# A third score bank and a copied maximum bank in a blockwise attention

### Which function is being tuned?

```python
q = _lowrank(xh, Uq, Vq, bq)
k = _lowrank(xh, Uk, Vk, bk)
v = _lowrank(xh, Uv, Vv, bv)
scores = jnp.einsum('bqhd,bkhd->bhqk', q, k) / DH ** 0.5
attn = jax.nn.softmax(scores, axis=-1)
out = jnp.einsum('bhqk,bkhd->bqhd', attn, v)
```

### Which lines change?

The bank of `ps_misc` becomes a third score bank, and `score_banks` works out at build time which of three banks each score tile takes. For cycles 3 and 4 of a unit the third bank is lent to the closing of the unit before. The sums of the two raw chunks move from cycles 14 and 0 to cycle 3, beside GpSimd's sum; the two groups of transposes move from cycles 4 and 6 to cycles 3 and 4. TensorE now issues both scores of a pair together, and waits for each bank's last reader only.

In the maxima, VectorE reduces three of the four banks from PSUM and the fourth from `max_copy` in SBUF, where ScalarE copies it once a cycle, after the fourth exp. TensorE may write the four banks again when the reduce of three and the copy are both done. ScalarE waits, before it overwrites a raw chunk, for the closing that reads it.

```diff
@@ -1195,10 +1195,33 @@
 RAW_CHUNKS = (13, 15)
 DMA_PAIRS = ((3, 4), (5, 6), (7, 8), (9, 10), (11, 12))
 DMA_BEFORE_ADD = (2, 2, 3, 4, 5)
-CLOSE_Z_IN = 3
-TURN_Z_IN = 4
-TURN_O_IN = 6
+CLOSE_IN = 3
+NORM_IN = 4
 TURN_MAX_IN = 13
+RINGS = 3
+
+
+def score_banks(tiles, per_cyc):
+
+
+
+    users = [w for j in range(tiles) for w in ((j, "m") if j == TURN_MAX_IN * per_cyc + 1 else (j,))]
+    order, last, laps = list(range(RINGS)), {}, []
+    for lap in range(3):
+        bank, after = {}, {}
+        for w in users:
+            if w == CLOSE_IN * per_cyc + 2:
+                after["z"] = last.get(RINGS - 1)
+                last[RINGS - 1] = ("z", lap)
+                order.remove(RINGS - 1)
+            if w == (NORM_IN + 1) * per_cyc + 2:
+                order.insert(0, RINGS - 1)
+            k = order.pop(0)
+            order.append(k)
+            bank[w], after[w], last[k] = k, last.get(k), (w, lap)
+        laps.append((bank, {w: (x[0], lap - x[1]) for w, x in after.items() if x}))
+    assert laps[1] == laps[2] and laps[0][0] == laps[1][0]
+    return laps[1]
 
 
...
+        max_copy = sb("max_copy", [P, 2, 512])
-        ps_s = psum("ps_s", [P, 2, UQ])
+        ps_s = psum("ps_s", [P, RINGS, UQ])
         ps_acc = psum("ps_acc", [P, UQ])
-        ps_misc = psum("ps_misc", [P, 512])
+
+        ps_close = ps_s[:, RINGS - 1]
 
...
-                nc.vector.reduce_max(part_max[:, :, t, c], ps_max[:], AX.X).then_inc(part_max_done, 1)
+                nc.vector.reduce_max(part_max[:, 0:HG - 1, t, c], ps_max[:, 0:HG - 1], AX.X).then_inc(three_max_done, 1)
+                dve.wait_ge(max_copied, unit * FOURS + n + 1)
+                nc.vector.reduce_max(part_max[:, HG - 1:HG, t, c], max_copy[:, n % 2:n % 2 + 1], AX.X).then_inc(part_max_done, 1)
                 if n == FOURS - 1:
+                    dve.wait_ge(three_max_done, unit * FOURS + FOURS)
                     dve.wait_ge(part_max_done, unit * FOURS + FOURS)
...
                 for un in range(BU):
                     unit = b * BU + un
                     carry = un > 0 or not first_batch
                     for i in range(NCYC):
+                        if carry and i == CLOSE_IN:
+                            invert(unit - 1)
+                        if carry and i == NORM_IN:
+                            normalize(unit - 1, un)
                         ahead = un + 1 + (i + MAX_LEAD) // FOURS
                         if ahead < BU or not last:
                             part_max_of(unit + ahead - un, (i + MAX_LEAD) % FOURS)
-                        if carry and i == TURN_Z_IN:
-
-                            invert(unit - 1)
-                        if carry and i == TURN_O_IN:
-                            normalize(unit - 1, un)
...
+            def copy_max(unit, n, first_unit=False):
+
+                act.wait_ge(max_scores, unit * FOURS + n + 1)
+                if n >= 2 or not first_unit:
+                    act.wait_ge(part_max_done, unit * FOURS + n - 1)
+                nc.scalar.copy(max_copy[:, n % 2], ps_max[:, HG - 1]).then_inc(max_copied, 1)
+
...
+            for n in range(FOURS):
+                copy_max(0, n, first_unit=True)
+            row_of_max(0, BANK["m"], first_unit=True)
+            for n in range(MAX_LEAD):
+                copy_max(1, n)
 
...
+                        if k in RAW_CHUNKS and before:
+                            act.wait_ge(z_done, unit)
...
-                        nc.scalar.activation(probs[:, c % RING, h], ps_s[:, j % 2], ACT.Exp, scale=SCALE
+                        nc.scalar.activation(probs[:, c % RING, h], ps_s[:, BANK[j]], ACT.Exp, scale=SCALE
                                              ).then_inc(exp_done, 1)
                         if carry and j == 1:
                             copy_acc(unit)
-                        if carry and j == CLOSE_Z_IN * PER_CYC + 3:
+                        if carry and j == CLOSE_IN * PER_CYC + 1:
                             copy_z(unit)
-                        if j == TURN_MAX_IN * PER_CYC and (un + 1 < BU or not last):
-                            row_of_max(unit + 1, 1)
+                        if j == TURN_MAX_IN * PER_CYC + 1 and (un + 1 < BU or not last):
+                            row_of_max(unit + 1, BANK["m"])
+                        if h == HG - 1:
+                            ahead = un + 1 + (c + MAX_LEAD) // FOURS
+                            if ahead < BU or not last:
+                                copy_max(unit + ahead - un, (c + MAX_LEAD) % FOURS)
...
-                    pe.wait_ge(part_max_done, unit * FOURS + n)
+                    pe.wait_ge(three_max_done, unit * FOURS + n)
+                    pe.wait_ge(max_copied, unit * FOURS + n)
...
-                        if c in RAW_CHUNKS:
-                            if c == RAW_CHUNKS[0] and carry:
-
-                                pe.wait_ge(o_done, n)
+                        last.then_inc(pv_done, 1)
+
+                    def close_z(n, k):
+
+                        if k == (un - 1) % BU:
+                            after_last("z")
+                        for c in RAW_CHUNKS:
                             for h in range(HG):
-                                last = nc.tensor.matmul(ps_misc[h * DH:(h + 1) * DH, :], ones[:, 0:DH],
-                                                        probs[:, c % RING, h], start=(c == RAW_CHUNKS[0]), stop=False)
-                        last.then_inc(pv_done, 1)
-
-                    def close_z(n, k):
-
+                                nc.tensor.matmul(ps_close[h * DH:(h + 1) * DH, :], ones[:, 0:DH], probs[:, c % RING, h],
+                                                 start=(c == RAW_CHUNKS[0]), stop=False)
                         pe.wait_ge(pool_added, n * ADDS + ADDS)
                         for h in range(HG):
-                            last = nc.tensor.matmul(ps_misc[h * DH:(h + 1) * DH, :], ones[:, 0:DH],
+                            last = nc.tensor.matmul(ps_close[h * DH:(h + 1) * DH, :], ones[:, 0:DH],
                                                     pool_sum[:, k % 2, h], start=False, stop=True)
                         last.then_inc(z_done, 1)
 
...
+                    def after_last(w):
+
+                        x, before = AFTER[w]
+                        if x == "m" and before == 0 and not turns:
+                            x, before = AFTER["m"]
+                        if x == "z" and not carry:
+                            x, before = AFTER["z"]
+                        if before and not carry:
+                            if BANK[w] == BANK["m"]:
+                                pe.wait_ge(max_row_done, 1)
+                        elif x == "z":
+                            pe.wait_ge(o_done, unit)
+                        elif x == "m":
+                            pe.wait_ge(max_row_done, unit + 2 - before)
+                        else:
+                            pe.wait_ge(exp_done, (unit - before) * TILES + x + 1)
 
                     def score(j):
                         c, h = divmod(j, HG)
                         rows = slice(0, LAST_ROW[h])
-                        nc.tensor.matmul(ps_s[:, j % 2], ks[rows, g, h, c * P:(c + 1) * P], qs[rows, un % NQB, h, :],
+                        after_last(j)
+                        nc.tensor.matmul(ps_s[:, BANK[j]], ks[rows, g, h, c * P:(c + 1) * P], qs[rows, un % NQB, h, :],
                                          start=True, stop=True).then_inc(scores, 1)
...
                     for i in range(NCYC):
-                        turning = i == TURN_MAX_IN and (un + 1 < BU or not last)
                         j = i * PER_CYC
-
-                        if i > 0 or carry:
-                            pe.wait_ge(exp_done, unit * TILES + j - 1)
                         score(j)
-                        if i > 0 or carry:
+                        score(j + 1)
+                        if i == TURN_MAX_IN and turns:
+                            after_last("m")
+                            turn_max(unit + 1, BANK["m"])
+                        if i > 0:
                             pe.wait_ge(exp_done, unit * TILES + j)
-                        if turning:
-
-                            turn_max(unit + 1, 1)
-                        else:
-                            if i == 0 and not carry:
-                                pe.wait_ge(max_row_done, 1)
-                            score(j + 1)
-                        if i > 0:
                             pv(unit, un, i - 1)
                         elif carry:
+                            pe.wait_ge(exp_done, unit * TILES)
                             pv(unit - 1, (un - 1) % BU, NC - 1)
-                        if carry and i == CLOSE_Z_IN:
-                            close_z(unit - 1, un - 1)
-                        if turning:
-                            pe.wait_ge(max_row_done, unit + 2)
-                            score(j + 1)
-                        for n in range(2, PER_CYC):
-
```

(47 more changed lines are left out.)

### What did one profiled run look like?

The page is one execution under the profiler, slowest core; times in us unless marked ns, Lnnn a source line. Parts: engine busy times, 40 slices in busy tenths (PEclk is TensorE's granted clock), DMA queues, the critical chain, the costliest instruction groups (busy, mean ns, idle before and its releaser), DMA issues. The chain is left out here.

```text
span 4926.1 us, 68711 instructions
## 1 busy us (share of the span) xinstructions
PE 3955.4 (80%) x21202; PEld 1529.9 (31%) x21202; DVE 3260.9 (66%) x3752; ACT 2829.5 (57%) x5585; POOL 2797.8 (57%) x966
## 2 busy tenths in 40 slices
PE   0157486599999999999999999999999999920176
PEld 0134354133333333333333333333333333300133
DVE  8744465677777767767776776776677777549644
ACT  4143364366666666666666666666666666634043
POOL 0011000377777777777777777778777777843111
PEclk9999788699999999999999999999999999965588
DMA  6200599557567665756756575675667666467200
GB/s 222 96 9 5 182 344 327 112 108 162 124 143 157 129 145 116 161 122 137 160 126 142 123 161 123 135 160 124 138 129 157 132 137 126 90 193 247 78 2 8
DMA packets 316561, 676.11 MB, mean 137 GB/s; under 512 B 24780, under 2 KB 208608, under 8 KB 268832
## 3 DMA queue, kind: packets, MB, share of 16 engines
q0 software_dynamic: 48000, 340.81, 34.1%
q1 hardware_dynamic: 234624, 297.04, 21.1%
q10 hardware_dynamic: 33568, 33.69, 2.0%
HBM read 198.90 MB, written 136.48 MB: 68 GB/s over the span
## 5 line engine op out<-in xcount | busy, mean ns | idle before, releaser
L1448 DVE TENSOR_REDUCE at_part_max<-at_ps_max 128x4 f32<-128x2048 f32 x1024 | 2347.9, 2293 | 1020.0 <-PE at_ps_max L1575 1019.1
L1547 ACT ACTIVATE at_probs<-at_ps_s 128x512 f32<-128x512 f32 x4096 | 2234.3, 596 | 1042.8 <-PE at_ps_s L1644 988.3
L1428 POOL TENSOR_TENSOR at_pool_sum<-at_pool_sum,at_probs 128x2048 f32<-128x2048 f32 x448 | 2056.9, 4591 | 302.4 <-DMA at_probs<-at_probs 289.1
L1644 PE MATMUL at_ps_s<-at_qs,at_ks 97*128 97x512 f32 (+1 forms) x4096 | 1715.2, 471 | 71.0 <-ACT at_probs L1547 36.3
L1644 PEld LDWEIGHTS at_ps_s<-at_qs,at_ks 97*128 97x128 f32 (+1 forms) x4096 | 681.9, 188 | 1495.0 <-ACT at_probs L1547 1205.9
L1608 PE MATMUL at_ps_acc<-at_probs,at_v 128*32 128x512 f32 x8192 | 1095.8, 607 | 0.9 <-ACT at_probs L1547 0.9
L1575 PE MATMUL at_ps_max<-at_ks,at_qs 32*128 32x512 f32 x4096 | 524.8, 500 | 90.0 <-DVE at_part_max L1448 43.3
L1405 POOL DMA_DIRECT2D at_probs<-at_probs x320 | 282.4, 882 | 483.9 <-PE at_ps_acc L1608 457.9
L1428 POOL TENSOR_TENSOR at_pool_sum<-at_probs 128x2048 f32<-128x2048 f32 x64 | 292.5, 4570 | 95.6 <-ACT at_probs L1547 95.6
L1575 PEld LDWEIGHTS at_ps_max<-at_ks,at_qs 32*128 32x128 f32 x4096 | 197.9, 183 | 444.0 <-DVE at_part_max L1448 297.1
L238 PE MATMUL s_pt<-s_ident,s_sall 128*128 128x128 f32 x2 | 0.9, 447 | 360.2 <-DVE s_sall L205 360.2
(11 more groups left out here) (193 smaller groups left out, 2466.2 us busy)
## 6 DMA issues: line engine op xcount, KB each, us to landing
at_probs<-at_probs POOLq DMA_DIRECT2D x320, 1024.0 KB, 7.4
qk_parts<-pr_hi SPq DMA_DIRECT2D x32, 1024.0 KB, 6.1
qk_parts<-pr_lo SPq DMA_DIRECT2D x32, 1024.0 KB, 6.1
at_qs<-qk_parts SPq DMA_DIRECT2D x320, 64.0 KB, 2.0
at_ks<-qk_parts SPq DMA_DIRECT2D x80, 256.0 KB
s_x<-in_x SPq DMA_DIRECT2D x16, 1024.0 KB, 7.8
after_ffn<-s_y ACTq DMA_DIRECT2D x16, 1024.0 KB, 8.5
pr_x<-after_ffn SPq DMA_DIRECT2D x8, 2048.0 KB
```

The source lines that it names most:

```text
L1428: nc.gpsimd.tensor_tensor(acc, a, probs[:, c % RING], ALU.add).then_inc(pool_added, 1)
L1448: nc.vector.reduce_max(part_max[:, :, t, c], ps_max[:], AX.X).then_inc(part_max_done, 1)
L1547: nc.scalar.activation(probs[:, c % RING, h], ps_s[:, j % 2], ACT.Exp, scale=SCALE).then_inc(exp_done, 1)
L1644: nc.tensor.matmul(ps_s[:, j % 2], ks[rows, g, h, c * P:(c + 1) * P], qs[rows, un % NQB, h, :], start=True, stop=True).then_inc(scores, 1)
```

### How fast was the old version?

| | before |
|---|---|
| median of three runs | 4926.08 us |
| profiled execution, its own time | 4928.43 us |
| its span | 4926.1 us |
| PE / DVE / ACT / POOL busy, share of the span | 80% / 66% / 57% / 57% |
| granted TensorE clock, mean of the span | 0.931 |
| granted clock, 1000 to 3900 us | 0.99 to 1.00 |
| the 1024 reduces of the maxima (L1448), busy, and idle before them | 2347.9 us, 1020.0 us |
| the 4096 exps (L1547), busy, and idle before them | 2234.3 us, 1042.8 us |
| the 512 GpSimd additions (L1428), busy, and idle before them | 2349.4 us, 398.0 us |

### Faster or slower?

The kernel now needs 1.7% less time.

The changed kernel took 4840.15 us in the median (4836.76 to 4852.13, four runs) against 4926.15 us before: a ratio of 0.9828, 95% interval 0.9812 to 0.9844, 86 us off. That is on the side that was forecast and within the range of 4670 to 4870 us, but it is less than half of the 175 us that the sum gave.

The account below looks back on a forecast made before the run. The prediction took two 3.1 us loops, the maxima and TensorE's order, to bound the plain attention cycle. A mean cycle of 3.0 to 3.15 us against 3.29 gave about 175 us off 4926: 4750 us, between 4670 and 4870.

Parts of the forecast that it names:

- the 175 us that the sum gave: Attention: mean cycle from 3.29 us to 3.0 to 3.15, taken as 0.17 us times 1024, about 175 us off.
- are moved, not removed, so they save nothing: Closing of a unit: its sums and transposes are only moved to other cycles, a saving of nothing.
- has room: GpSimd, busy 2349.4 us, could be slowed by VectorE's new reduce from SBUF, but was said to have room.
- The two loops: Plain attention cycle: maxima 3.08 us and TensorE's order 3.1 us both bound it; to fall to about 2.5 and 2.85.
- a handing over: Maxima's loop: 0.24 us from the reduce's end until TensorE writes the banks again, counted in its 3.08 us.
- About 2.85 us for TensorE and 2.86 for ScalarE: New attention cycle: TensorE about 2.85 us with both pairs at 0.66; ScalarE 2.86, four exps of 2.27 plus a copy.
- the forecast of 2.4: Maxima: VectorE's total stays near 2.4 us a cycle, a reduce of about 1.72 plus the second reduce.
- the forecast of 3.0 to 3.15: Attention: new mean cycle of 3.0 to 3.15 us against 3.29 before.
- the feared payer: ScalarE's copy holds back exps: cycle 3.3 us against 3.1, about 200 us more, 5130 us; 0.12 for slower overall.
- VectorE's reduce from SBUF against GpSimd: Maxima: VectorE's new reduce from SBUF could slow GpSimd, busy 2349.4 us; no size given.

### Why was the prediction right on the side and wrong on the size?

**The main cause.** The change took 86 us off instead of 175 because GpSimd's sum of the denominators came too late for the closing, in which TensorE sums over it in cycle 3 of the next unit. GpSimd adds eight times 4.6 us and issues five DMAs of 0.9 us in a unit, 40.9 us of 52.3, and waits 5.8 us for DMA sums and 5.6 us for products. While a unit lasted 53.4 us, the closing's last sum came 3 us after GpSimd's last addition, in the median. With cycles of 2.76 us TensorE arrived first in 58 of 63 units, and the closing cycle took 8.75 us in the mean instead of the 6.03 that it took in the five units in which GpSimd was on time: 2.72 us times 63 units are 171 us of gain that were given back. With one of GpSimd's additions left out, so that one chunk is missing from the denominators, the changed kernel took 4681.5 us instead of 4840.2; the same omission moved the kernel before only from 4927.3 to 4917.2.

**How much there was to gain.** With the closing moved one cycle later, GpSimd waited for almost no product ahead of a unit's first pair (0.02 us in the mean; 1.07 in the changed kernel, 1.61 before), and its additions and landings alone filled a round of 52.0 us. Before the change the unit took 53.4 us. So an estimate from these two numbers is that, with GpSimd's work as it was, any faster cycle could take only some 1.4 us off a unit, 90 us in all, however much TensorE, VectorE and ScalarE gained. It is rough, since the landings vary with the pace; the shortest unit measured with all of GpSimd's work was 51.85 us.

**The step that failed** is the sentence that the sums of the closing "are moved, not removed, so they save nothing", together with the half sentence that GpSimd "has room". Moving costs when what is moved waits for another engine, and room was judged by the busy time of GpSimd's additions over the span, 2349 of 4926 us. GpSimd's room per unit is what counts: 53.4 us less the additions, the issues and the landings that it has to wait for. I had shortened the unit to 48 to 50 us in the same text, without asking what else has to fit.

**The two loops.** The prediction had both the maxima and TensorE's order closing at 3.1 us. Only the second did. With the third bank alone the plain cycle fell to 2.90 us, which is the maxima's loop; with the copy alone it stayed at 3.10 us and the kernel took 4936 us. The 0.24 us between a reduce and the next maxima was TensorE's own order, read as a handing over; it is 0.06 us where the reduce is the bound. The error cost nothing in the sum, since both parts were in the change.

**The new cycle.** About 2.85 us for TensorE and 2.86 for ScalarE were forecast, 2.76 came. VectorE's two reduces take 1.76 and 0.68 us, 2.44 together against the forecast of 2.4. With one of GpSimd's additions left out the whole unit came to 49.73 us, 3.11 a cycle, inside the forecast of 3.0 to 3.15, and the missing term is GpSimd's. ScalarE's 2.86 was too high: four exps and the copy left it 0.20 us idle in a plain cycle of 2.76 us, so they take 2.56 us.

**The 175 us were too low as a sum.** They were 0.17 us times 1024, from a mean cycle of 3.29 us before, which is 3370 us over 1024. The unit of 53.39 us makes that mean 3.34 us, and from the first product to the last there are 3411 us; the middle of 3.0 to 3.15 would also have given 0.215 and not 0.17 us. With GpSimd's addition left out 245 us came off (4926 to 4682 us). So it is partly luck that the forecast range holds the measured time: a start and a step taken too small made up for a part of what GpSimd's missing term cost.

**ScalarE, the feared payer.** It was not the bound. Its copy had a mean of 596 ns, as forecast, and its work is the same in the kernel with that addition left out, which ran 159 us faster. Moving the closing one cycle later brought only 7 us (4833 us), which looked like ScalarE's hand, but there too the last sum started 0.05 us after GpSimd's last addition; the wait for DMA sums had grown from 5.8 to 8.9 us a unit while the wait for products shrank from 5.6 to 2.1.

**VectorE's reduce from SBUF against GpSimd.** GpSimd's addition took 4594 ns in the mean before, 4596 after, so the new reduce doesn't slow it. The Trainium skill, "SBUF — State Buffer", section "Who interferes with whom", says that `tensor_reduce` on this chip never contends with GpSimd for the port pair that the two engines share. The trace agrees with its 4594 and 4596 ns.

**What stays open.** The kernel with the third bank alone was 17 us faster than the full change, though its plain cycle is longer: its unit is 0.41 us shorter (51.85 against 52.26), 26 us in 63 units, and it starts its first product 9 us later. Both units lie near GpSimd's round of 52 us. In the full change a longer wait at the closing and more time at the lower clock (below) go with the longer unit, but no run separates them. Near five of the seven loop boundaries two products lie 9.4 us apart after the change and 6.7 before, where plain cycles have 2.76 and 3.10; that is some 15 us in all, and its cause was not looked into.

### What carries over to other kernels?

When a cycle gets shorter, redo the budget of every in-order engine for the new length, its waits inside the chain included; GpSimd, busy for 57% of the span, was the next bound here, its round of about 52 us standing against a unit of 53.4. Work that consumes another engine's result shouldn't be moved without asking when that result is ready. A gap between two instructions is a handing over only if the second one waited for the first; if it was still in its engine's queue behind other work, the loop has slack.

### What did the runs show of the hardware?

A stall costs TensorE more than its own length. At the loop boundary TensorE and ScalarE stand still for over 6 us, and the first products afterwards run at half speed. The timeline of the changed kernel:

```profile
2586.10 1.22 PE L1710 MATMUL at_ps_s<-at_qs,at_ks 97*128 97x512 f32 x2 [6.24 <-issue]
...
2587.24 1.94 PE L1657 MATMUL at_ps_acc<-at_probs,at_v 128*32 128x512 f32 x8
...
2592.14 1.94 PE L1657 MATMUL at_ps_acc<-at_probs,at_v 128*32 128x512 f32 x8
...
2596.22 1.07 PE L1657 MATMUL at_ps_acc<-at_probs,at_v 128*32 128x512 f32 x8
```

The product takes 1.94 us twice and then 1.07. Two windows of the same trace (columns: the window, its length, busy time and instructions of TensorE, its weight loads, VectorE, ScalarE and GpSimd, then the granted clock as a share of 2.4 GHz, the DMA share and GB/s) put the granted clock beside it:

```profile
2587.00:2594.00 7.00, 7.00 (x25) 1.70 (x24) 2.35 (x2) 4.35 (x8) 5.99 (x2) 0.50 0.63 153
2596.00:2599.00 3.00, 3.00 (x21) 0.96 (x19) 2.59 (x3) 2.64 (x6) 2.92 (x1) 1.00 1.04 210
```

It is 1.2 GHz after the stall and 2.4 again a few cycles later. From 1000 us on, the attention spent 24 us at the lower clock before the change and 205 us after it; with one of GpSimd's additions left out 92, with the closing a cycle later 116. Before the change the clock fell five times, each time at a loop boundary. After it the clock fell 25 times: five times at a boundary (55 us), and 20 times (150 us) in a closing in which TensorE had stood waiting for GpSimd's addition. The mean granted clock from 1500 to 3800 us went from 0.99 to 0.96. The Trainium skill, "TensorE: Matmul & The Clock Gate", section "What's actually happening", says that the clock is throttled by default and activity releases the throttle, and the fall after a stall agrees with it. How much of the missing gain is clock was not separated. The cycle behind the closing shows a part: it took 4.97 us in the 13 units in which the clock was low and 3.49 at the full clock, 19 us in all. In the kernel with the closing later the time at the lower clock was 89 us less and the kernel only 7 us faster, which suggests that most of that time is hidden behind GpSimd; no run shows it alone.

The reduces nearly fit a line: 1536 elements from PSUM took 1759 ns, 2048 elements 2293 ns, 512 elements from SBUF 676 ns. That is 0.53 to 0.54 us for 512 more elements, and splitting off a quarter costs VectorE 0.14 us (1.759 + 0.676 - 2.293).
